# Slot attention: key norms from moments kept earlier, keys scaled on GpSimd, and a new order of the work in a unit

## The chip, the cores and the metric

The kernel runs on one core of one Trainium2 chip. The metric is the time of one execution in microseconds of device time: the median of three runs was 2927.72 us (2922.83 to 2932.64). All data are float32.

## What is computed

A block of six stages in a row on 4096 tokens of width 128 (128 batches of 32), each with its own layer norm and a residual sum: cross-attention to a context, linear attention, soft experts, slot attention, rotary attention, a routed MLP. The change touches the first, for a by-product, and the fourth. The context `P` has 257 rows of 128 per batch and is the same in both.

```
# slot attention; slots: 32 per batch, P: 257 rows per batch
Pn = P * rsqrt(mean(P * P, -1) + 1e-6) * input_norm_w
k_proj, v_proj = Pn @ Wk.T, Pn @ Wv.T
for _ in range(3):
    sn = slots * rsqrt(mean(slots * slots, -1) + 1e-6) * slot_norm_w
    scores = einsum('bkd,bmd->bkm', sn @ Wq.T, k_proj) * 128 ** -0.5
    attn = softmax(scores, axis=-2)
    attn = attn / (sum(attn, -1, keepdims=True) + 1e-6)
    updates = einsum('bkm,bmd->bkd', attn, v_proj)
    slots = gru_cell(updates, slots, ...)      # gates r, z and a candidate n
# cross-attention: xn = (x - mean(x)) * rsqrt(var(x) + 1e-5) over the same rows of P
```

## The kernel before

**The slot stage** (`slot_attention`, L1264) starts with a layer norm of the residual into `slots`, beside which SP loads the weights. A short set-up block multiplies weight matrices on TensorE and folds the norms' weights into them (L1306 to L1321). Then `slot_rounds` (L1333) does the three rounds.

The 128 batches go in 8 groups of 16. A group takes 6 units: 3 rounds of two halves of 8 batches, 256 columns of slots each; 48 units in all. Unit u makes the scores and the softmax of its half, and in the same unit the gates of unit u-1 are made; so a half's slots are ready (`slots_ready`) one unit after its attention, in time for its next round, two units on. Each unit also prepares 2 or 3 batches of keys of the next group (`coming`, L1434; the last group has none to prepare), in one of two buffers `keys[p]`.

Every engine has its own queue, written out by hand in the functions named `unit`; the queues meet only through semaphores. In the kernel before:

- SP loads raw keys into 4 buffers, 2 transfers a batch (L1466, L1468), and reuses a buffer after `keys_ready`.
- ScalarE squares the raw keys with running sums (`squares`, L1614); GpSimd adds the epsilon and takes the power -1/2 (`key_norm`, L1484 and L1488); VectorE scales the keys (`scale_keys`, L1701), three passes a batch; TensorE turns them (`turn_keys`, L1513) and ScalarE copies them out (`keep_keysT`, L1621).
- For the slots, VectorE squares (L1744), TensorE projects the raw slots (L1552) and takes the mean of the squares (L1556), VectorE adds the epsilon (`keep_mean`, L1748), GpSimd takes the power (L1495), and ScalarE multiplies the scores with it as it copies them out of PSUM (`keep_scores`, L1625). Scores come in two halves of four batches that share one PSUM bank (`scores`, L1521), and are turned (`turn_scores`, L1528).
- Softmax over the slots: VectorE takes maximum and difference (`below_max`, L1719 and L1721), ScalarE the exponential (L1629), VectorE sum, reciprocal and share (L1727, L1729, L1734); TensorE mixes (`mix`, L1538), VectorE divides by the mass (`take_update`, L1708 to L1712), TensorE turns the update (L1545) and ScalarE copies it (L1642).
- Gates: TensorE L1577 (r), L1584 and L1585 (z), L1586 (candidate's input), L1595 and L1599 (recurrent products); ScalarE tanh L1650, L1655, L1660 and half of the hidden product L1665; VectorE L1764 to L1784.

TensorE's order in a unit before was: scores of half 0, turn the update of u-1, turn scores 0, scores 1, r, turn scores 1, a key batch, z and candidate, a key batch, mix 0, hidden product, a key batch, recurrent r, mix 1, and then `transform_slots` of u+1, which is the projection and the mean of squares. VectorE's order was: keys, maximum 0, keys, maximum 1, softmax 0, half of the gates, softmax 1 between the rest of the gates, square, update, mean.

**The cross-attention** (`cross_attention_batches`) takes one batch of context per step. VectorE makes mean and variance of each row (L620, L631); GpSimd makes from them the scale (L433, L436) and the shift (L438), three steps ahead; ScalarE normalises (L563), GpSimd multiplies with a row of weights (L445), TensorE turns the keys (L496). VectorE also normalises the probabilities (L641). Row 256 of every batch is normed ahead, from `meanvar` in `cross_attention`.

## Time and profile before

| what | us or share |
|---|---|
| median of three runs | 2927.72 |
| the profiled execution, its own time | 2928.32 |
| its span, first to last instruction | 2926.5 |
| TensorE busy, of the span | 87% |
| VectorE busy | 60% |
| ScalarE busy | 42% |
| GpSimd busy | 24% |
| mean granted TensorE clock | 0.928 |
| slot rounds, loading of the first keys | 1907.5 to 1952.8 |
| slot rounds, the 48 units and the last gates | 1952.8 to 2544 |

A line of the trace in order of time gives the start, the duration, the engine, the line of the kernel, the operation, what it writes and reads, how many instructions are merged in it, and in brackets how long its engine had been idle and what ended that. PE is TensorE, DVE VectorE, ACT ScalarE, POOL GpSimd. The ends of matmuls are modelled. The granted clock is TensorE's, as a share of full speed; the levels are 1.2 and 2.4 GHz.

### The profile page before, as it was taken

The page shows a single profiled execution, that of the slowest core. Times are in us where ns is not written, and L with a number is a line of the kernel's source. Part 1 is how long each engine was busy: PE and PEld are TensorE (multiplying, and loading weights), DVE is VectorE, ACT ScalarE, POOL GpSimd, SP SyncE. Part 2 cuts the span into 40 slices and gives each one's busy share as a digit, 9 for nine tenths or more (in the row PEclk, how much of TensorE's full clock was granted, in tenths as well). Part 3 has the DMA queues.
Part 4 walks back from the last instruction along what each step waited for, and adds up shares of the span by engine and source line. Part 5 has one row for each costly group of instructions (what it writes and reads, how often), then busy time and mean ns, then how long its engine had stood idle before and what let it go on. Part 6 is the DMA issues. An engine that isn't in the chain of part 4 may idle for free. (4 is left out here: it accounts for less than half of the span.)

```text
span 2926.5 us, 81409 instructions
## 1 busy us (share of the span) xinstructions
PE 2560.6 (87%) x31767; PEld 1898.7 (65%) x31767; DVE 1769.6 (60%) x4548; ACT 1243.4 (42%) x3704; POOL 692.5 (24%) x1487
## 2 busy tenths in 40 slices
PE   6999999989999999999999988848887888766668
PEld 4888888844348999999999972325555555423224
DVE  2777777748864444444444425637777777579954
ACT  2777777740003222232232222246666665332236
POOL 1666666610000000000000000032222222056620
PEclk7999999999999999999999997959999989877879
DMA  2111111132000000000000010011111110000000
GB/s 73 33 30 30 32 31 30 31 145 59 1 6 7 9 14 9 14 8 9 14 8 9 12 40 0 8 41 32 31 32 29 31 30 17 8 1 1 0 8 29
DMA packets 87033, 69.64 MB, mean 24 GB/s; under 512 B 5065, under 2 KB 84433, under 8 KB 85713
## 3 DMA queue, kind: packets, MB, share of 16 engines
q1 hardware_dynamic: 86736, 65.34, 7.3%
q8 instruction: 229, 3.75, 0.5%
q14 instruction: 68, 0.55, 0.1%
HBM read 56.93 MB, written 8.26 MB: 22 GB/s over the span
## 5 line engine op out<-in xcount | busy, mean ns | idle before, releaser
L965 ACT COPY a_v_sb<-banks 128x512 f32<-128x512 f32 x256 | 169.0, 660 | 546.9 <-PE banks L892 546.9
L981 DVE SCALAR_TENSOR_TENSOR a_q_sb<-banks,a_ks_sb 128x512 f32<-128x512 f32 x256 | 177.0, 692 | 267.2 <-PE banks L892 267.2
L892 PE MATMUL banks<-a_xnc_sb,xT_sb 128*64 128x128 f32 x4096 | 269.9, 274 | 7.3 <-DMA a_xnc_sb<-a_xn 6.7
L892 PE MATMUL banks<-a_xnc_sb,a_wv_sb 128*64 128x128 f32 x4096 | 268.6, 273 | 0.0
L935 PE MATMUL banks<-a_out_sb,a_wo_sb 64*128 64x128 f32 x4096 | 261.2, 278 | 0.9 <-DVE a_xc_sb L1002 0.9
L935 PEld LDWEIGHTS banks<-a_out_sb,a_wo_sb 64*128 64x128 f32 x4096 | 238.1, 188 | 9.2 <-DVE a_out_sb L991 1.0
L892 PEld LDWEIGHTS banks<-a_xnc_sb,xT_sb 128*64 128x64 f32 x4096 | 233.6, 138 | 10.0 <-issue 8.3
L1071 POOL COPY e_share_sb<-e_weight_sb 128x32 f32<-128x32 f32 (+1 forms) x8 | 1.6, 211 | 989.5 <-SPq L1026 922.3
L892 PEld LDWEIGHTS banks<-a_xnc_sb,a_wv_sb 128*64 128x64 f32 x4096 | 233.9, 137 | 0.0
L769 PE MATMUL banks<-a_xn_sb,a_wk_sb 128*64 128x512 f32 x1024 | 221.7, 596 | 2.4 <-PEq L96 2.4
L786 DVE SCALAR_TENSOR_TENSOR a_acc_sb<-banks,a_acc_sb 128x512 f32<-128x512 f32 x248 | 171.6, 692 | 41.9 <-PE banks L769 41.9
L970 ACT ACTIVATE a_norm_sb<-banks,eps 128x8 f32<-128x8 f32 x256 | 68.6, 268 | 293.8 <-PE banks L926 293.8
L987 DVE RECIPROCAL a_rnorm_sb<-a_norm_sb 128x8 f32<-128x8 f32 x256 | 50.7, 198 | 216.3 <-ACT a_norm_sb L970 216.3
L769 PEld LDWEIGHTS banks<-a_xn_sb,a_wk_sb 128*64 128x64 f32 x1024 | 88.5, 138 | 135.6 <-issue 135.6
L1880 POOL TENSOR_TENSOR r_spread_sb<-r_kT_sb,r_own_head_sb 128x512 f32<-128x512 f32 x128 | 142.9, 1152 | 130.1 <-PE banks L1912 77.9
L445 POOL TENSOR_TENSOR x_keys_sb<-x_xhat_sb,x_g_row_sb 128x256 f32<-128x256 f32 x128 | 142.0, 1110 | 125.1 <-ACT x_xhat_sb L563 79.4
L926 PE MATMUL banks<-a_v_sb,a_q_sb 64*64 64x65 f32 x8192 | 149.8, 221 | 17.2 <-issue 13.7
L991 DVE TENSOR_TENSOR a_out_sb<-banks,a_rnorm_sb 128x512 f32<-128x512 f32 x256 | 163.0, 642 | 0.0
L926 PEld LDWEIGHTS banks<-a_v_sb,a_q_sb 64*64 64x64 f32 x8192 | 132.0, 134 | 34.8 <-DVE a_q_sb L981 16.1
L507 PE MATMUL banks<-x_keysT_sb,x_query_sb 128*128 128x289 f32 x512 | 148.0, 412 | 1.1 <-DVE x_query_sb L649 0.9
L666 DVE COPY x_out_sb<-banks 128x256 f32<-128x256 f32 x128 | 54.3, 425 | 148.7 <-PE banks L527 148.7
L526 PE MATMUL banks<-x_probsT_sb,x_keys_sb 128*128 128x256 f32 x512 | 134.7, 386 | 2.4 <-ACT x_probsT_tail_sb L576 2.2
(281 smaller groups left out, 5403.3 us busy)
## 6 DMA issues: line engine op xcount, KB each, us to landing
x_raw_sb<-ctx SPq DMA_DIRECT2D x128, 128.0 KB, 2.1
s_raw_sb<-ctx SPq DMA_DIRECT2D x128, 86.0 KB
s_raw_sb<-ctx SPq DMA_DIRECT2D x128, 42.5 KB
a_wo_sb<-a_wo SPq DMA_DIRECT2D x2, 2048.0 KB, 31.9
xT_sb<-xT SPq DMA_DIRECT2D x1, 2048.0 KB, 7.7
a_wk_sb<-a_wk SPq DMA_DIRECT2D x1, 2048.0 KB, 9.2
a_x<-xT_sb SPq DMA_DIRECT2D x1, 2048.0 KB, 13.7
a_xn<-a_xn_sb SPq DMA_DIRECT2D x1, 2048.0 KB, 8.2
```

The lines of the kernel that those rows point to most:

```text
L445: pool.tensor_tensor(keys[k][:, :, :], xhat[k % 2][:, :, :], g_row[:, :].unsqueeze(1).to_broadcast([P, 2, D]), ALU.mult).then_inc(media_re ...
L507: pe.matmul(score_bank[f], q[:, f * P:(f + 1) * P], keysT[k % 2][:, score_cols[f]], start=True, stop=True).then_inc(scores_ready, 1)
L526: pe.matmul(mix_bank[k % 2], keys[k][:, t, :], probsT[:, t, :], start=(t == 0), stop=False)
L769: last = pe.matmul(banks[h % 4][r * LD:(r + 1) * LD, :], wk[:, h * LD:(h + 1) * LD], xn[:, r * LROWS + b * CH:r * LROWS + (b + 1) * CH], s ...
L786: dve.scalar_tensor_tensor(mine[:, :], banks[h % 4][:, :], 0.0, mine[:, :], ALU.max, ALU.add).then_inc(k_added, 1)
L892: last = pe.matmul(bank[r * LD:(r + 1) * LD, i * LN:(i + 1) * LN], w[:, h * LD:(h + 1) * LD], xnc[k][:, r, :], start=True, stop=True)
L926: last = pe.matmul(banks[at + r][a * LH:(a + 1) * LH, m * (LH + 1):(m + 1) * (LH + 1)], q[rows, n, :], v[rows, n, :], start=True, stop=True)
L935: last = pe.matmul(y_bank[a][:, 0:LN], wo[rows, j, :], out[k][rows, j, :], start=(j == 0), stop=(j == LH - 1))
L965: act.copy(v[:, :, g * HB:(g + 1) * HB], v_bank[g % 2][:, :].rearrange("p (h n) -> p n h", n=LN)).then_inc(v_kept, 1)
L981: dve.scalar_tensor_tensor(q[:, :, g * HB:(g + 1) * HB], q_bank[g % 2][:, :].rearrange("p (h n) -> p n h", n=LN), 0.0, sums, ALU.max, ALU. ...
L991: dve.tensor_tensor(out[k][:, :, :].rearrange("p j (r s) -> p r j s", r=2)[:, :, :, 4 * g:4 * g + 4], pair_view(first_bank[g % 3])[:, :, : ...
L1880: pool.tensor_tensor(spread[q % 2][:, j, :, :], k, m, ALU.mult).then_inc(spread_ready, 1)
```

## The change

It has three parts. First, the cross-attention keeps the mean and variance of every context row: GpSimd copies them each step into a tile `moments`, and SP stores that at the end of the stage into device memory (`x_moments`). The set-up block of the slot stage reads it back and makes from it all key scales at once (`key_rstd`): the mean of squares is mean² + variance, its power -1/2 is made with Ln and Exp on ScalarE, and two rounds of transposes bring it to the layout of the keys. Second, the keys are no longer squared by ScalarE nor scaled by VectorE: GpSimd scales a batch in one product (`scale_keys`), 86 x 384. Third, the order of a unit changes on all engines: the next unit's projection, mean of squares and first half of the scores are issued before this unit's last mix; the gates of unit u-1 come in one run between the score halves and the softmax; the slots' square goes from VectorE to ScalarE; the mean of squares lies in another PSUM bank, so the first mix waits for it to be read (`mean_kept`).

The diff, cut to its core:

```diff
@@ cross_attention_batches, SP and GpSimd
             run_steps(sp, step, B, U)
+            sp.wait_ge(moments_kept, B)
+            sp.dma_start(core.d["x_moments"], moments[...]).then_inc(moments_stored, 16)
+            sp.wait_ge(moments_stored, 16)
...
                 pool.tensor_tensor(rstd[k % 2][:, :], vareps[:, :], minus_half[:, :], ALU.pow).then_inc(rstd_ready, 1)
+                pool.tensor_copy(moments[:, bass.ds(n, 1), :, :].rearrange("p b t m -> p (b t) m"),
+                                 meanvar[k % 2][:, :, :]).then_inc(moments_kept, 1)
@@ slot_attention, set-up: ScalarE
+                act.preload_act_table_set(LN_EXP_SET)
+                act.wait_ge(msq_ready, 4)
+                act.activation(key_msq[:, :, :], key_msq[:, :, :], ACT.Ln, bias=core.eps6[:, 0:1]).then_inc(log_ready, 1)
...
+                act.activation(key_msq[:, :, :], key_msq[:, :, :], ACT.Exp, scale=-0.5).then_inc(rows_ready, 1)
@@ set-up: VectorE's last two of four passes, after TensorE's two rounds of transposes
+                dve.wait_ge(rows_turned, 1)
+                dve.tensor_copy(key_rows[:, 0:2 * P], banks[2][:, 0:2 * B]).then_inc(rows_kept, 1)
+                dve.wait_ge(cols_turned, 1)
+                dve.tensor_copy(key_rstd[:, :, :], banks[3][0:ST, 0:3 * B].rearrange("p (t b) -> p b t", t=3))
@@ slot_rounds, GpSimd
+        def scale_keys(n, p, b):
+            landed(pool, n, b % R)
+            r = key_rstd[:, bass.ds(n, 1), :].rearrange("p b t -> p (b t)").unsqueeze(2).to_broadcast([ST, 3, D])
+            pool.tensor_tensor(keys[p][:, b, :, 0:D], raw[b % R][:, :, :], r, ALU.mult).then_inc(keys_ready, 1)
         def unit(u, g, i, p):
             if inside(u, UN):
+                invert_norm(u)
+                if i == 0 and inside(u - 1, UN):
+                    pool.wait_ge(mix_ready, 2 * u)
+                for n, b in coming(g, i):
+                    scale_keys(n, 1 - p, b)
@@ TensorE: mix
-            if q == 0 and inside(u - 1, UN):
-                pe.wait_ge(update_ready, u)
+            if q == 0:
+                if inside(u - 1, UN):
+                    pe.wait_ge(update_ready, u)
+                if inside(u + 1, UN):
+                    pe.wait_ge(mean_kept, u + 2)
@@ TensorE: the unit as it is after
+        def first_scores(u, g, i, p):
+            if i == UG:
+                g, i, p = g + 1, 0, 1 - p
+            if i == 0:
+                pe.wait_ge(keysT_ready, g * GB + GB)
+            pe.wait_ge(query_kept, u + 1)
+            scores(u, i, p, 0)
...
+                scores(u, i, p, 1)
+                turn_scores(u, 0)
                 turn_update(u - 1)
+                turn_scores(u, 1)
+                pe.matmul(z_bank, hh_w[:, 1, :], ...)        # recurrent z
                 pe.wait_ge(updT_ready, u)
                 pe.matmul(r_bank, in_w[:, 0, :], updT[:, :], ...)
                 pe.matmul(z_bank, in_w[:, 1, :], updT[:, :], ...)
                 pe.matmul(xn_bank, in_w[:, 2, :], updT[:, :], ...)
+                turn_keys(first of the coming)
                 pe.wait_ge(tanh_r_ready, u)
                 pe.matmul(hn_bank, hh_w[:, 2, :], sl, ...).then_inc(hn_ready, 1)
+                pe.wait_ge(hn_kept, u + 1)
+                pe.matmul(r_bank, hh_w[:, 0, :], sl, ...)
+                transform_slots(u + 1, g, i + 1)
+                turn_keys(second)
                 mix(u, i, p, 0)
                 turn_keys(third, where there is one)
+                first_scores(u + 1, g, i + 1, p)
                 mix(u, i, p, 1)
@@ ScalarE: the unit as it is after, by function
+   keep_scores 0, keep_scores 1, copy of updT, tanh_r, exponentials 0, tanh_z, exponentials 1, cand,
+   keep_keysT first, half_hn, square_slots(u + 1), keep_query(u + 1), keep_keysT the others
@@ VectorE: the unit as it is after, by function
+   below_max 0, below_max 1, the whole of the gates of u - 1 (to slots_ready), softmax 0,
+   keep_mean(u + 1), softmax 1, take_update
```

## Rows read from the trace of the kernel before

**Rows 1.** Busy time by engine, the slot rounds' units; clock, DMA share, GB/s last

```profile
1952.80:2544.00 591.20, 480.24 (x4659) 306.39 (x4657) 440.50 (x1343) 351.34 (x1266) 152.76 (x272) 0.91 0.09 26
```

**Rows 2.** Timeline of TensorE, the projection L1552 of three units in a row

```profile
2066.17 0.70 PE L1552 MATMUL banks<-s_slots_sb,s_qk_w_sb 128*128 128x256 f32 x2
2077.14 0.70 PE L1552 MATMUL banks<-s_slots_sb,s_qk_w_sb 128*128 128x256 f32 x2
2088.89 0.70 PE L1552 MATMUL banks<-s_slots_sb,s_qk_w_sb 128*128 128x256 f32 x2
```

**Rows 3.** Timeline of all engines, one unit with two new batches

```profile
2210.62 0.87 PE L1538 MATMUL banks<-s_keys_sb,s_attn_sb 86*32 86x129 f32 x24
...
2211.42 0.70 PE L1552 MATMUL banks<-s_slots_sb,s_qk_w_sb 128*128 x2
...
2211.95 0.42 DVE L1712 TENSOR_TENSOR s_update_sb<-banks,s_rmass_sb 128x256 f32<-128x256 f32 x1
...
2212.49 0.16 DVE L1748 TENSOR_SCALAR s_mean_sq_sb<-banks 128x2 f32<-128x2 f32 x1
...
2213.68 0.48 ACT L1625 ACTIVATE s_score_sb<-banks,s_srstd_sb 128x258 f32<-128x258 f32 x1 [0.18 <-POOL s_srstd_sb L1495]
...
2214.21 0.53 PE L1528 MATMUL banks<-ident_sb,s_score_sb 128*86 128x128 f32 x3 [0.44 <-ACT s_score_sb L1625]
...
2214.67 0.64 PE L1521 MATMUL banks<-s_keysT_sb,s_query_sb 128*32 128x258 f32 x8
2214.78 0.55 DVE L1719 TENSOR_REDUCE s_big_sb<-banks 86x12 f32<-86x384 f32 x1 [1.49 <-PE banks L1528]
...
2215.24 0.70 PE L1577 MATMUL banks<-s_updT_sb,s_in_w_sb 128*128 128x256 f32 x2
...
2216.27 0.39 PE L1513 MATMUL banks<-ident_sb,s_keys_sb 86*128 86x86 f32 x3
...
2216.97 0.59 PE L1585 MATMUL banks<-s_updT_sb,s_in_w_sb 128*128 128x256 f32 x2
...
2217.40 0.59 PE L1586 MATMUL banks<-s_updT_sb,s_in_w_sb 128*128 128x256 f32 x2
2217.54 0.54 DVE L1727 TENSOR_REDUCE s_total_sb<-s_less_sb 86x12 f32<-86x384 f32 x1
...
2217.65 0.52 ACT L1629 ACTIVATE s_less_sb<-s_less_sb 86x384 f32<-86x384 f32 x1 [0.20 <-DVE s_less_sb L1721]
2218.08 0.45 ACT L1655 ACTIVATE s_tanh_z_sb<-banks,s_half_b_sb 128x256 f32<-128x256 f32 x1
...
2218.37 0.55 DVE L1734 TENSOR_TENSOR s_attn_sb<-s_less_sb,s_rtotal_sb 86x384 f32<-86x384 f32 x1
...
2221.67 0.87 PE L1538 MATMUL banks<-s_keys_sb,s_attn_sb 86*32 86x129 f32 x24
```

**Rows 4.** Timeline, cross-attention: VectorE's L641 and GpSimd's L445 in two steps

```profile
300.51 0.74 DVE L641 TENSOR_TENSOR x_probs_sb<-x_probs_sb,x_rtotal_sb 128x578 f32<-128x578 f32 x1
300.52 1.31 POOL L445 TENSOR_TENSOR x_keys_sb<-x_xhat_sb,x_g_row_sb 128x256 f32<-128x256 f32 x1 [0.92 <-POOL x_shift_sb L438]
...
304.77 0.73 POOL L445 TENSOR_TENSOR x_keys_sb<-x_xhat_sb,x_g_row_sb 128x256 f32<-128x256 f32 x1 [0.92 <-POOL x_shift_sb L438]
```

**Rows 5.** Durations of the rotary stage's product on GpSimd, ns: shortest, median, longest

```profile
L1880 POOL TENSOR_TENSOR r_spread_sb<-r_kT_sb,r_own_head_sb x128: 1038/1046/1578, 2579.5 to 2799.3; 128x512 f32<-128x512 f32 x128
```

**Rows 6.** Timeline: the last key batch ahead of the first unit, and its scores

```profile
1949.45 0.31 ACT L1614 ACTIVATE s_junk_sb<-s_raw_sb 86x128 f32<-86x128 f32 x1 [1.07 <-DMA s_raw_sb<-ctx]
...
1951.73 0.67 DVE L1701 TENSOR_SCALAR s_keys_sb<-s_raw_sb,s_krstd_sb 86x128 f32<-86x128 f32 x3 [1.79 <-POOL s_krstd_sb L1488]
...
1956.11 1.09 PE L1521 MATMUL banks<-s_keysT_sb,s_query_sb 128*32 128x258 f32 x8 [1.39 <-ACT s_query_sb L1633]
```

**Rows 7.** Cross-attention: a GpSimd copy's durations; who waited for whom (total, times, longest)

```profile
L426 POOL COPY x_keysT_sb<-x_tailT_sb x384: 208/213/217, 58.0 to 598.2; 128x33 f32 x168, 128x33 f32<-128x33 f32 x24
ACT x_xhat_sb L563 <- POOL x_shift_sb L438: 11.3, 1, 11.3
```

More of the change, by code:

```diff
@@ L350, in cross_attention_batches @@
         eps = sb("eps", [P, 2])
+        moments = sb("moments", [P, B, 2, 2])
         negmax = [sb(f"negmax{k}", [P, 2]) for k in range(2)]
@@ L1571, in unit @@
             if inside(u, UN):
-                turn_scores(u, 0)
-                scores(u, i, p, 1)
+                turn_scores(u, 1)
             if inside(u - 1, UN):
+                pe.matmul(z_bank, hh_w[:, 1, :], slots[:, bass.ds(at(g, i - 1), HS)], start=True, stop=False)
                 pe.wait_ge(updT_ready, u)
                 pe.matmul(r_bank, in_w[:, 0, :], updT[:, :], start=False, stop=True).then_inc(r_ready, 1)
-            if inside(u, UN):
-                turn_scores(u, 1)
-                pe.wait_ge(mean_kept, u + 1)
-                for n, b in news[:1]:
-                    turn_keys(n, 1 - p, b)
-            if inside(u - 1, UN):
-                pe.matmul(z_bank, hh_w[:, 1, :], slots[:, bass.ds(at(g, i - 1), HS)], start=True, stop=False)
                 pe.matmul(z_bank, in_w[:, 1, :], updT[:, :], start=False, stop=True).then_inc(z_ready, 1)
@@ L1587, in unit @@
             if inside(u, UN):
-                for n, b in news[1:2]:
+                for n, b in news[:1]:
                     turn_keys(n, 1 - p, b)
-                mix(u, i, p, 0)
                 sl = slots[:, bass.ds(at(g, i), HS)]
@@ L1610, in _, with square_slots @@
     def _(act):
-        def squares(n, k):
-            landed(act, n, k % R)
-            for t in range(3):
-                last = act.activation(junk[:, t, :], raw[k % R][:, t, :], ACT.Square,
-                                      accum_out=sumsq[k % R][:, t:t + 1])
-            last.then_inc(sumsq_ready, 1)
-            act.wait_ge(sumsq_ready, n + 1)
+        def square_slots(u, g, i):
+            act.wait_ge(cleared, 1)
+            if inside(u - 2, UN):
+                act.wait_ge(slots_ready, u - 1)
+            if inside(u - 1, UN):
+                act.wait_ge(msq_ready, u)
+            act.activation(sq[:, :], slots[:, bass.ds(at(g, i), HS)], ACT.Square).then_inc(sq_ready, 1)
         def keep_keysT(n, p, b):
@@ L1651, in unit @@
             if inside(u, UN):
-                exponentials(u, 1)
+                exponentials(u, 0)
             if inside(u - 1, UN):
@@ L1655, in unit @@
                 act.activation(tanh_z[:, :], z_bank, ACT.Tanh, scale=0.5, bias=half_b[:, 1:2]).then_inc(tanh_z_ready, 1)
-            for n, b in news[1:2]:
-                keep_keysT(n, 1 - p, b)
+            if inside(u, UN):
+                exponentials(u, 1)
             if inside(u - 1, UN):
@@ L1696, in _ @@
         ins.then_inc(cleared, 1)
-        def scale_keys(n, p, b):
-            dve.wait_ge(krstd_ready, n + 1)
-            for t in range(3):
-                last = dve.tensor_scalar(keys[p][:, b, t, 0:D], raw[b % R][:, t, :], krstd[b % R][:, t:t + 1],
-                                         float(D) ** 0.5, ALU.mult, ALU.mult)
-            last.then_inc(keys_ready, 1)
         def take_update(u):
@@ L1765, in unit @@
                                          ALU.mult).then_inc(reset_done, 1)
-                sl = slots[:, bass.ds(at(g, i - 1), HS)]
-                dve.wait_ge(tanh_z_ready, u)
-                dve.tensor_scalar(new_share[:, :], tanh_z[:, :], -0.5, 0.5, ALU.mult, ALU.add)
                 dve.wait_ge(reset_done, u)
```

166 lines of the change are left out of this document (78 added, 88 removed).

## The prediction

> **What bounds the kernel now.** I first read the busy time of the stretch that the change rewrites, the slot rounds [rows 1]. In 591.20 us TensorE is busy 480 us and VectorE 440 us, and the granted clock is 0.91: no engine is full, so the stage is limited by what waits for what. Then I read the spacing of the one matmul that each unit issues once, L1552, which projects the next unit's slots [rows 2]. From 2066.17 to 2077.14 a unit with two new batches takes 10.97 us; from 2077.14 to 2088.89 one with three takes 11.75 us. There are 48 units: seven of the eight groups have 4 units with three new batches and 2 with two (28 and 14); the last group has none (6 units, priced here like those with two).
>
> Third, one unit in order of time [rows 3]. It starts where the last mix (L1538) starts, at 2210.62, and ends at the next one of that kind, at 2221.67. VectorE does not get its first turned scores (L1719) before 2214.78, 4.16 us in. On that way lie: the projection behind the mix (2211.42), the mean square taken by VectorE (until 2212.65), GpSimd's power, and the scaled copy of scores at 2213.68, which the trace says waited for GpSimd. From 2214.78 on VectorE is nearly always occupied until its second softmax releases the next last mix (2221.67). So **a unit is a hole of 4.2 us and a VectorE run of 6.8 us.** The change attacks the hole.
>
> **The change part by part.**
>
> *Units reordered.* The scores' first half, the projection, the mean square and its power of unit u+1 move ahead of unit u's last mix; the gates of u-1 run as one run between score halves and softmax. I walk one unit, t = 0 at the start of the last mix of unit u-1, with durations of [rows 3] and 0.05 us per hand-over between engines (L1528 at 2214.21 follows a copy that ended at 2214.16).
> TensorE: a mix takes 0.80 (L1538 to L1552), so the second score half starts at 0.80 and takes 0.57 (L1521 to L1577); turned first scores 1.37 to 1.90 (0.53, the next follows after 0.46). The update is ready at 1.75 (L1712 ends 2212.37), is turned at 1.83, and the second scores at about 2.29 to 2.82. Four gate products follow at 0.43 each, each ending 0.59 after its start (L1585, L1586): the recurrent part of z at 2.75, r at 3.18 to 3.77, z to 4.20, the candidate's to 4.63.
> VectorE: two pairs below the maximum, each 2 x 0.55 and a gap of 0.04: from 1.94 to 3.09, then to 4.24 (TensorE's 2.82 is in time).
> ScalarE, at one instruction per 0.43 (L1629 to L1655): tanh of r at 3.82 to 4.30 (0.48, as L1625), exponentials 4.25, tanh of z 4.68, exponentials 5.11, candidate 5.54 to about 6.06 (0.52, as L1629).
> VectorE: the reset product at 4.35 and the sum after it end by 5.3, before the candidate; two more products of 0.42 (as L1712) end at 6.98: slots ready. The first softmax takes 1.38 (L1727 start to L1734 end), so to 8.36.
> TensorE: the projection waits for the slots and for the recurrent r product, which ScalarE's key copy and halved hidden product release at about 6.8: it starts at 7.23. From its start to the kept mean are 1.23 (L1552 at 2211.42, L1748 ends 2212.65): 8.46. The first mix waits for that mean, which is a **new wait**, and starts at 8.51; queued behind it are the last key turn, the next scores and the last mix. It is free at 9.31; next scores 0.57: 9.88, where the last mix starts. VectorE's second softmax ends 1.38 after 8.44, at 9.82: in time. A third batch turned in between costs 0.39 (L1513): 10.27.
> So a unit goes from 10.97 to 9.88 (1.09 less) and from 11.75 to 10.27 (1.48 less): 28 x 1.48 + 20 x 1.09 = **63.2 us less**. What is late next is that VectorE run, now 7.9 us long, behind a hole of 2.
> The unpriced unknown is the square, now ScalarE's over 256 columns: 0.31 (L1614, 128 columns) to 0.52 (L1629, 384 columns) [rows 3, 6]. It runs beside the projection (7.23 to 7.93), so either end hides.
>
> *Group edge.* First scores of a new group now wait, ahead of the last mix, for the copy of the last key turned just before: 0.39 to turn, 0.43 to 0.48 to copy, hand-overs, less what stood there. I take 0.6 seven times: **+4.1 us**; between 0 and 7 x 1.0.
>
> *Keys scaled on GpSimd.* Gone from VectorE are three L1701 passes a batch (0.67 in all), from ScalarE three squares with their sums, from GpSimd the add and power; GpSimd gains one product of 86x384. No such row exists. GpSimd's 128x256 product L445 took 0.73 alone [rows 4], its 128x512 L1880 at least 1.04 [rows 5]; 384 columns lie between, taken 0.9 (ends 0.73 and 1.58, L1880's longest). Three of them, with hand-overs about 3.1 us, run from about -0.1 (after the power, and behind VectorE's last softmax pass, see the lock below) to about 3.0. The first turn that needs one stands at 4.5 on TensorE, and needs only the first. Cost nothing, cover over 3 us. SP's loads now wait for GpSimd in place of VectorE, no later. If that cover were gone, each batch's lateness would stand before TensorE's turn one for one.
>
> **Lock.** In the cross-attention GpSimd's L445, issued 0.01 us behind VectorE's L641 (both inputs in SBUF), took 1.31 us, and 0.73 where it came first [rows 4]: it stood still for the 0.74 us of L641 less its own start-up. A product on GpSimd and a two-input VectorE operation exclude each other. In the walk GpSimd's first product falls due near the second softmax's last pass (two SBUF inputs; starts at 9.27). The power needs 1.03 from the kept mean to its consumer (L1748 to L1625), the softmax 0.83 from its start to that pass (L1727 to L1734): VectorE arrives first by 0.1 to 0.2 us, and GpSimd waits. That margin is thin; it makes the rival below.
> The Trainium skill's page "SBUF — State Buffer", section "Who interferes with whom", says the same in general: the pair of ports that VectorE and GpSimd share is an exclusive lock, and the one issued first keeps it for its whole instruction. The trace agrees with 1.31 against 0.73 us. By it the sum is 63 us where VectorE is first and about 25 where it is last.
>
> *Key norms.* GpSimd copies four numbers per step of the first stage, about 0.21 (nearest row a copy of 33 columns). ScalarE waited for GpSimd's shift once in the stage, at its start [rows 7], so nothing is late; if the cover were gone, 128 x 0.21 = 27 us. The store waits on SP for moments whose last comes some steps before the stage ends: hidden. The set-up block gains a chain of four VectorE passes at 0.41 to 0.55, two ScalarE ones at about 0.5, two rounds of transposes (0.53, twice that at the half clock of this block) and six hand-overs: about 4.9 us and small ones, of which 2 lie beside the present block: **+3.3 us**, between +2 and +5. Before the first unit, from a load's landing at 1949.45 to the scaled batch at 1952.40 are 2.95 us [rows 6]; now 0.9 and a hand-over, and ScalarE's squares no longer stand before the first scores (1956.11): **-2.9 us**, between -1.5 and -4. The loads themselves, not the engines, set the 2.4 us per batch there, so no more is gained.
>
> **Sum.** -63.2 + 4.1 + 3.3 - 2.9 = -58.7 us. The profiled execution took 2928.32 us (span 2926.5); the median of the runs is 2927.72, so 2869.6 and 2869.0: I say 2869.
>
> **The rivals.**
> *Walk holds (forecast), 0.58.* Own range 2845 to 2885: a hand-over more or less on each of 48 units is 2.4 us, and some ten sit on the path; the clock's dips, which lengthen single units, can shrink or stay.
> *TensorE dips less and hand-overs overlap, 0.12.* 0.3 us a unit more: 14 us, 2855, down to 2838. For it: the same scores took 1.09 at the half clock of the start [rows 6] and 0.64 in rows 3, and the stage's mean clock is 0.91. Against: a pause for the hidden product remains at 5.3 to 6.8.
> *GpSimd takes the lock first, 0.14.* The second softmax's last pass then waits 0.9 in the 42 units with new keys: +38 us, 2907. It decides if the power ends 0.2 us earlier than walked, ahead of the softmax's last pass.
> *The new wait only replaces the old, 0.08.* If slots, projection, mean and first mix take 1.2 us longer than walked, a unit stays as it was: 2869 + 48 x 1.2 = 2927. For it: the chain is serial and crosses four engines. Against: the softmax of the first half runs beside it.
> *Slower, 0.08.* If GpSimd's products run past 4.35 into the gates, each of them holds up one of the four two-input operations there by its own length, 0.9: 28 x 2.7 + 14 x 1.8 = 101 us on the path, more than the 59 gained: 2970. It decides when the three products end over 4.4 us after they start, some 1.5 each. Against: the held-up L445 took 1.31 [rows 4]. For it: L1880's 1.58 [rows 5].
>
> **How the numbers follow.** Faster by over 0.3% (about what a measurement of this kernel can tell from no change) is 0.58 + 0.12 + 0.14 and a little of the fourth: 0.85; within, 0.07; slower, 0.08. The range takes the first three: 2838 to 2907.
>
> **What would show it.** In the profile after: L1552's successors spaced at 9.9 and 10.3 us; the first turned scores' maximum 2 us behind the last mix; VectorE's run of 7.9; GpSimd's product at 0.9 to 1.3 and never the releaser of a key turn; the first mix released by the kept mean. A second-softmax pass well over 0.55, or TensorE idle before key turns, would show the lock or the slower rival; a first mix that waits over a microsecond for the mean, the fourth.

## The result, and the profile after

The changed kernel takes **2847.89 us** (median of 4 runs, 2847.61 to 2848.98) where the kernel before took 2927.35 us beside it: a ratio of 0.9728, 95% interval 0.9713 to 0.9742, or 79.5 us less. I had said 2869, 58.7 us less. The sign and the range hold; the saving is 21 us larger than its sum. The profiled execution took 2848.98 us, with a span of 2847.2 us and a mean granted clock of 0.932.

To see where the 21 us lie I cut both spans at the same points: the set-up block's first instruction, the first load of raw keys, TensorE's first scores (1956.11 in [rows 6], now 1960.90), VectorE's mass (L1708 before, L1737 after; the first thing that follows a unit's last mix) of the fourth and of the last unit, and the end. The busy time by window of the changed kernel, between the fourth and the last mass (columns as in [rows 1]):

```profile
2003.81:2458.07 454.26, 382.97 (x4252) 275.02 (x4244) 343.51 (x880) 236.36 (x583) 118.62 (x143) 0.94 0.11 30
```

and that of the kernel before between its own two:

```profile
2007.35:2536.29 528.94, 431.89 (x4266) 275.97 (x4266) 402.87 (x1230) 317.89 (x1144) 138.82 (x247) 0.93 0.09 26
```

| stretch | forecast, us | measured, us |
|---|---|---|
| before the set-up block (begins 1905.00, now 1904.82) | 0 | -0.2 |
| set-up block, to the first load (3.31, now 6.50) | +3.3 | +3.2 |
| first load to the first scores (47.80, now 49.58) | -2.9 | +1.8 |
| first scores to the mass of the fourth unit (51.24, now 42.91) | -3 x 1.23 = -3.7 | -8.3 |
| 44 units (528.94, now 454.26) | -44 x 1.23 = -54.2 | -74.7 |
| last mass to the end (390.21, now 389.13) | -1.2 | -1.1 |
| sum | -58.7 | -79.3 |

The 1.23 is the forecast's 63.2 - 4.1 us over 48 units. The set-up block and the end came out as written. The loading of the first keys and the first units each missed by some 4.7 us, in opposite directions; that they add up to the forecast's -6.6 is luck. The large miss is in **the units**: of the 21 us, 20.5 lie there. In these 44 units VectorE and ScalarE are each relieved (by 59 and 82 us); TensorE issues about as many products (4266, now 4252), is busy 49 us less and stands idle 71 us in place of 97. Its mean clock is 0.93, now 0.94. Where the clock is at its lower level it counts half, so by these rounded values some 74 us of the stretch were at that level before and 55 us after, an estimate.

The loading got slower, not faster. VectorE's first scaled batch of keys before (its sixteenth, at 1951.73, is in [rows 6]):

```profile
1915.01 0.68 DVE L1701 TENSOR_SCALAR s_keys_sb<-s_raw_sb,s_krstd_sb 86x128 f32<-86x128 f32 x3 [6.73 <-POOL s_krstd_sb L1488]
```

and after, GpSimd's first and sixteenth and the first scores:

```profile
1916.03 0.82 POOL L1529 TENSOR_TENSOR s_keys_sb<-s_raw_sb,s_key_rstd_sb 86x384 f32<-86x384 f32 x1 [56.41 <-DMA s_raw_sb<-ctx]
...
1957.76 0.82 POOL L1529 TENSOR_TENSOR s_keys_sb<-s_raw_sb,s_key_rstd_sb 86x384 f32<-86x384 f32 x1 [1.96 <-DMA s_raw_sb<-ctx]
...
1960.90 1.09 PE L1565 MATMUL banks<-s_keysT_sb,s_query_sb 128*32 128x258 f32 x8
```

That is 36.72 / 15 = 2.45 us a batch before and 41.73 / 15 = 2.78 after, 5.0 us more over 15 batches, and GpSimd waits for the load each time. In the order-only kernel below, where VectorE scales the keys, the pace is 2.79 as well (1916.82 to 1958.63), so GpSimd's product is not the reason; why the loads come more slowly, no run here shows. The first units, from the first scores to the fourth mass, before and after:

```profile
1956.11:2007.35 51.24, 42.65 (x375) 26.37 (x376) 34.11 (x104) 28.91 (x105) 12.49 (x24) 0.76 0.10 30
1960.90:2003.81 42.91, 35.60 (x396) 24.75 (x396) 30.56 (x72) 22.09 (x52) 14.53 (x18) 0.89 0.15 40
```

TensorE's clock was lower there before (0.76) than after (0.89), which the forecast had not priced.

One unit in order of time, answering to [rows 3]. t = 0 is 2222.01, the start of the last mix; it comes again at 2231.82:

```profile
2222.01 0.87 PE L1585 MATMUL banks<-s_keys_sb,s_attn_sb 86*32 86x129 f32 x24
...
2222.70 0.63 PE L1565 MATMUL banks<-s_keysT_sb,s_query_sb 128*32 128x258 f32 x8
...
2223.84 0.55 DVE L1748 TENSOR_REDUCE s_big_sb<-banks 86x12 f32<-86x384 f32 x1
...
2223.92 0.41 PE L1592 MATMUL banks<-ident_sb,s_update_sb 128*128 128x128 f32 x2
...
2224.17 0.49 PE L1572 MATMUL banks<-ident_sb,s_score_sb 128*86 128x128 f32 x3
...
2224.50 0.60 PE L1626 MATMUL banks<-s_slots_sb,s_hh_w_sb 128*128 x2
...
2224.93 0.59 PE L1628 MATMUL banks<-s_updT_sb,s_in_w_sb 128*128 128x256 f32 x2
...
2225.56 0.47 ACT L1694 ACTIVATE s_tanh_r_sb<-banks,s_half_b_sb 128x256 f32<-128x256 f32 x1 [0.82 <-PE banks L1628]
...
2225.93 0.51 ACT L1678 ACTIVATE s_less_sb<-s_less_sb 86x384 f32<-86x384 f32 x1
...
2226.35 0.46 ACT L1699 ACTIVATE s_tanh_z_sb<-banks,s_half_b_sb 128x256 f32<-128x256 f32 x1
...
2226.70 0.51 ACT L1678 ACTIVATE s_less_sb<-s_less_sb 86x384 f32<-86x384 f32 x1
...
2227.12 0.50 ACT L1704 ACTIVATE s_cand_sb<-s_cand_in_sb,vecs_sb 128x256 f32<-128x256 f32 x1
...
2228.18 0.42 DVE L1789 SCALAR_TENSOR_TENSOR s_slots_sb<-s_old_twice_sb,s_new_share_sb 128x256 f32 x1
...
2228.30 0.70 PE L1639 MATMUL banks<-s_slots_sb,s_hh_w_sb 128*128 x2 [1.22 <-ACT s_half_hn_sb L1711]
...
2228.84 0.59 PE L1599 MATMUL banks<-s_slots_sb,s_qk_w_sb 128*128 x2
...
2229.88 0.16 DVE L1768 TENSOR_SCALAR s_mean_sq_sb<-banks 128x2 f32<-128x2 f32 x1
...
2230.19 0.87 PE L1585 MATMUL banks<-s_keys_sb,s_attn_sb 86*32 86x129 f32 x24
...
2231.82 0.85 PE L1585 MATMUL banks<-s_keys_sb,s_attn_sb 86*32 86x129 f32 x24
```

The hole of 4.16 us ahead of VectorE's first maximum is now 1.83 (2223.84), from there VectorE runs to the second softmax, and the order of events is the walk's. But each event is earlier than the walk put it, by 0.46 us at the end (9.81, walked 10.27). And TensorE has one pause left, 1.22 us ahead of L1639.

The second thing to see is that units aren't alike. Starts of the projection (L1599) are spaced 9.32 to 9.41 us with two new batches and 9.72 to 9.79 with three, 10.3 to 10.4 at a group's edge; but in two stretches (1980 to 2092 and 2343 to 2393) 13 units take 9.98 to 10.0, whatever they prepare (the others there are two edges and one unit of 12.52), and outside them about every fifth unit takes 12.5 or more. The first kind is the lock. GpSimd's product and VectorE's share pass, by timeline, in a unit of either stretch:

```profile
2044.33 2.71 POOL L1529 TENSOR_TENSOR s_keys_sb<-s_raw_sb,s_key_rstd_sb 86x384 f32<-86x384 f32 x3
2044.35 1.22 DVE L1763 TENSOR_TENSOR s_attn_sb<-s_less_sb,s_rtotal_sb 86x384 f32<-86x384 f32 x1
...
2221.40 0.56 DVE L1763 TENSOR_TENSOR s_attn_sb<-s_less_sb,s_rtotal_sb 86x384 f32<-86x384 f32 x1
...
2221.47 1.17 POOL L1529 TENSOR_TENSOR s_keys_sb<-s_raw_sb,s_key_rstd_sb 86x384 f32<-86x384 f32 x1
```

Where GpSimd starts 0.02 us ahead, the pass takes 1.22 us instead of 0.55; where VectorE is 0.07 ahead, the product takes 1.17. The Trainium skill's page "SBUF — State Buffer", section "Who interferes with whom", has this as a lock that the first issued holds for its whole instruction. These rows agree to within 0.13 us: strictly one behind the other, the pass would take 1.35 us in the first unit (0.82 - 0.02 + 0.55) and the product 1.30 in the second (0.55 - 0.07 + 0.82).

Who comes first goes by groups of units. By the kernel (`run_steps`, L61) the groups 3 to 6 run on every engine as two turns of a loop, and the groups 1, 2, 7 and 8 are written out. In the loop GpSimd has a register operation ahead of each of its 64 products (4 groups of 16 batches); its durations in ns, and its first and last start:

```profile
L1529 POOLq FUSED_REGOPS  x64: 52/55/61, 2086.9 to 2321.5; - x64
```

These 0.05 us are over half of the 0.09 between 0.02 us ahead and 0.07 behind, and the passes are long in the groups 1, 2 and 7 and in none of the loop. No run takes the operation away, so this cause is argued from where it stands and how long it is.

The second kind is the clock. The busy time of a long unit's first 6.8 us, and of the unit before it (granted clock is the third value from the end):

```profile
2113.14:2119.90 6.76, 6.76 (x75) 4.71 (x76) 2.58 (x8) 2.00 (x5) 2.61 (x3) 0.52 0.13 37
2103.41:2110.20 6.79, 6.67 (x88) 4.65 (x88) 4.98 (x14) 3.68 (x10) 3.40 (x4) 1.00 0.16 44
```

The clock is at its lower level nearly throughout (0.52), and TensorE has no pause in that stretch: the same work takes longer. Three more units of 10.65 to 10.85 us are at the lower level for a shorter time (0.84 on average).

Three more readings of after. By timeline, the set-up block's first product, its last pass and the first load behind it; then a group's edge, and in the last row a pause of TensorE for which the trace has no releaser. That last one is in the 25th unit, the first of the loop's second turn:

```profile
1904.82 0.46 PE L1327 MATMUL banks<-s_wk_sb,s_wq_sb 128*128 128x128 f32 x2 [2.43 <-PEq L96]
...
1909.60 0.55 DVE L1375 COPY s_key_rstd_sb<-banks 86x384 f32<-86x384 f32 x1 [0.96 <-PE banks L1336]
...
1911.32 0.28 SPq L1511 DMA_DIRECT2D s_raw_sb<-ctx  x1
...
2207.75 0.64 PE L1565 MATMUL banks<-s_keysT_sb,s_query_sb 128*32 128x258 f32 x8 [0.54 <-ACT s_keysT_sb L1670]
...
2211.98 0.79 PE L1565 MATMUL banks<-s_keysT_sb,s_query_sb 128*32 128x258 f32 x8 [2.92 <-issue]
```

The durations of GpSimd's product (shortest, median, longest), and who waited for it (us, times):

```profile
L1529 POOL TENSOR_TENSOR s_keys_sb<-s_raw_sb,s_key_rstd_sb x128: 817/824/1181, 1916.0 to 2386.6; 86x384 f32<-86x384 f32 x128
...
  PE banks L1557: 38.7, 16
```

The product takes 0.82 us alone; TensorE's key turns waited for it 16 times, the 16 batches of the prologue, whose loads set the pace, and in no unit.

In the cross-attention, the group of GpSimd's new copy:

```profile
L443 POOL COPY x_moments_sb<-x_meanvar_sb 128x4 f32 (+1 forms) x128 | 23.8, 186 | 0.0
```

ScalarE's only wait for GpSimd's shift (total, times, longest), answering to [rows 7]:

```profile
ACT x_xhat_sb L571 <- POOL x_shift_sb L446: 11.4, 1, 11.4
```

and the stage's last addition by timeline:

```profile
616.61 0.35 DVE L679 SCALAR_TENSOR_TENSOR xT_sb<-banks,x_vo_b_sb,xT_sb 128x128 f32<-128x128 f32 x1 [2.15 <-PE banks L492]
```

Its counterpart before, L671, started at 617.43. The copy is hidden.

### The profile page after: what moved, and what is told of

Same layout as the page of the kernel before. It is cut to its first block and busy times, and to the rows that moved or that the text cites. A ratio compares the mean times of both kernels' runs of the same rounds, so it can differ in the third digit from the quotient of the medians.

```text
span 2847.2 us, 80024 instructions
## 1 busy us (share of the span) xinstructions
PE 2506.4 (88%) x31772; PEld 1897.8 (67%) x31772; DVE 1698.0 (60%) x4122; ACT 1139.3 (40%) x2989; POOL 677.8 (24%) x1487
## 5 line engine op out<-in xcount | busy, mean ns | idle before, releaser
L453 POOL TENSOR_TENSOR x_keys_sb<-x_xhat_sb,x_g_row_sb 128x256 f32<-128x256 f32 x128 | 141.0, 1102 | 125.5 <-ACT x_xhat_sb L571 79.5
L1529 POOL TENSOR_TENSOR s_keys_sb<-s_raw_sb,s_key_rstd_sb 86x384 f32<-86x384 f32 x128 | 114.6, 915 | 104.3 <-DMA s_raw_sb<-ctx 86.5
```

The lines of the kernel that those rows point to most:

```text
L453: pool.tensor_tensor(keys[k][:, :, :], xhat[k % 2][:, :, :], g_row[:, :].unsqueeze(1).to_broadcast([P, 2, D]), ALU.mult).then_inc(media_re ...
L1529: pool.tensor_tensor(keys[p][:, b, :, 0:D], raw[b % R][:, :, :], r, ALU.mult).then_inc(keys_ready, 1)
```

## The experiments

Three questions. Which part of the change brings the gain? What do the lock and the half clock cost? Where was the walk wrong? In the diffs the lines that only carry names are left out.

**Order only, keys only.** The two big parts, each alone. First the new order with the products on VectorE:

```diff
@@ GpSimd, unit
-                for n, b in coming(g, i):
-                    scale_keys(n, 1 - p, b)
@@ VectorE, unit
+            for n, b in news[:-1]:
+                scale_keys(n, 1 - p, b)
             if inside(u, UN):
                 below_max(u, 0)
+                for n, b in news[-1:]:
+                    scale_keys(n, 1 - p, b)
                 below_max(u, 1)
```

> The changed kernel, but each batch's keys are scaled on VectorE, with one 86x384 product a batch at the places where the old kernel had its three passes; GpSimd keeps only the power of the query's norm. The new order of the units and the key norms from the moments stay. Theory: in the changed kernel VectorE hardly pauses from its first maximum to its second softmax pass (below-max pairs, reset product and softmax follow each other without a gap), so in the new order every product costs its own 0.55 us: 112 x 0.55 = 62 us on top of 2848, less about 10 us of softmax passes that no longer meet GpSimd: about 2900. Rival: the order of the units alone carries the gain and the products still fit beside other work: 2850 to 2860.

Measured: 2906.43 us (2900.12 to 2914.25), ratio 0.9907 (0.988 to 0.9935). Second, the units of the kernel before on TensorE, ScalarE and VectorE, with the moments, the set-up and GpSimd's product of the new one:

```diff
@@ VectorE, unit of the kernel before
-            for n, b in news[:-1]:
-                scale_keys(n, 1 - p, b)
...
-                for n, b in news[-1:]:
-                    scale_keys(n, 1 - p, b)
@@ ScalarE: squares(n, b) and its calls are gone
@@ GpSimd: unit of the changed kernel
```

> The changed kernel's key norms from the moments and its key product on GpSimd, with the old order of the units on TensorE, ScalarE and VectorE. Theory: in the old order two of a unit's three scalings lie in the 4.2 us hole at the unit's start and cost nothing, and the one between the two maxima costs its 0.67 us: 42 x 0.67 = 28 us less than 2927, so about 2900; together with the other kernel of this call the two parts alone would then save about 27 each, and about 25 of the 79 us would come only from both together. Rival: the second maximum waits for TensorE's turned scores anyway, and the old order alone sets the time: 2920 to 2930.

Measured: 2904.11 us (2899.99 to 2906.72), ratio 0.9904 (0.9886 to 0.9921). Both came out within 7 us of the theory, and both rivals are out. Alone, the parts save 0.9 to 1.0% each, together 2.7%: some 25 of the 80 us need both (0.8%). With keys only, regular units take 10.8 to 11.0 us whether they prepare two batches or three, so the third batch's 0.78 us is gone but the hole is not. With order only, the hole is gone, but VectorE, which has hardly a gap left from its first maximum to its second softmax, carries the products, and TensorE waits longer. TensorE's group for L1627 (after's L1639) and VectorE's for the product, order only:

```profile
L1627 PE MATMUL banks<-s_slots_sb,s_hh_w_sb 128*128 (+1 forms) x90 | 34.5, 468 | 77.8 <-ACT s_half_hn_sb L1699 77.8
...
L1725 DVE TENSOR_TENSOR s_keys_sb<-s_raw_sb,s_key_rstd_sb 86x384 f32<-86x384 f32 x104 | 54.7, 546 | 3.0 <-issue 3.0
```

That is 77.8 us over 45 units, 1.73 a unit instead of 1.22. Regular units are at 10.3 and 10.8, and 18 others are longer than 11.9 us, against 5 after the change (the 25th unit, below, left out in both). So part of the 62 us came as half clock, not as VectorE's own time.

**The lock away, and the pause filled.** One wait on GpSimd keeps its products behind the share pass; and, separately, two products on TensorE fill its pause.

```diff
@@ GpSimd, unit
                 if i == 0 and inside(u - 1, UN):
                     pool.wait_ge(mix_ready, 2 * u)
+                elif inside(u - 1, UN):
+                    pool.wait_ge(attn_ready, 2 * u)
```

> The changed kernel with one more wait on GpSimd: the unit's key products start only after VectorE's second softmax pass of the unit before, so the two never meet. Theory: about 15 of the 96 passes took 1.23 us instead of 0.55, and these units were spaced 9.98 instead of 9.3 to 9.8, so 15 x 0.68 = 10 us less: 2838. Rival: the stretches in which the pass is long have no units at half the clock, and with the pass short they get one of them (2.8 us extra) every five units: 2 to 3 more of them give back 6 to 8 us, 2844 to 2846, no difference that counts.

Measured: 2848.48 us (2837.5 to 2853.71), ratio 0.9702 (0.9676 to 0.9727): not told apart from the changed kernel. The rival holds. VectorE's passes, durations of all 96:

```profile
L1765 DVE TENSOR_TENSOR s_attn_sb<-s_less_sb,s_rtotal_sb x96: 553/553/556, 1965.3 to 2458.6; 86x384 f32<-86x384 f32 x96
```

None meets GpSimd any more, the 13 units at 9.98 are gone, and 9 units are longer than 11.9 us instead of 5. In this execution, what the lock had cost, the clock took. It was the slowest of the four (2853.71); at 2.8 us a unit the 16 us between it and the fastest (2837.5) would be some six such units, an estimate, so their number need not be the same in every execution.

```diff
@@ TensorE, unit, ahead of the wait for hn_kept
+                if inside(u - 1, UN):
+                    pe.wait_ge(less_ready, 2 * u + 1)
+                    for _ in range(2):
+                        pe.matmul(turned_bank[0][:, 0:HS], in_w[:, 0, :], updT[:, :], start=True, stop=True)
                 pe.wait_ge(hn_kept, u + 1)
```

> The changed kernel with two additional products on TensorE in each unit (of the update with the gate weights, into a bank that is free then, never read), placed in its pause of 1.2 us before the recurrent product of r. The result is the same; the work is more. Theory: the units of 12.5 us and more in which TensorE's granted clock falls to half follow from TensorE's pauses; with the pause filled they vanish: six of them, 2.8 us each and one of 5, about 19 us less: 2830. Rival: the pause has nothing to do with it, the two products fit into it (0.86 of 1.2 us) and the time stays at 2848; or they make the clock fall more often, 2855 and up.

Measured: 2836.57 us (2833.5 to 2838.74), ratio 0.9672 (0.9656 to 0.9688). No unit but the 25th is longer than 10.5 us, so the half-clock units are gone, as the theory said; the saving is 11 us, not 19: five units of 2.8 us make 14, and the 25th, which I had counted among them, grew by 3 (17.86, it was 14.83). The passes stay as long as they were.

**Both, and half the filling.**

> Both edits of the two kernels before together: GpSimd's key products wait for VectorE's second softmax pass, and TensorE's pause before the recurrent product of r is filled with two additional products that nothing reads. Theory: each edit hid the other's gain; with no half-clock units left and no long pass, a group of six units is 10.3 + 9.4 + 9.8 + 9.7 + 9.3 + 9.7 = 58.2 us throughout; the filled kernel still had some three groups with 9.99 in five units, 2.0 us more each: 6 us less than 2837, so 2830. Rival: the half-clock units come back once the passes are short, whatever fills the pause: 2840 to 2848.

Measured: 2827.0 us (2825.11 to 2828.37), ratio 0.9653 (0.9636 to 0.967); 3 us under the theory; the rival is out. From the fourth on all units are regular but the 25th (18.96). Its window over the same 44 units:

```profile
2000.75:2434.73 433.98, 402.01 (x4428) 291.85 (x4420) 335.18 (x880) 236.53 (x583) 110.34 (x144) 0.99 0.11 31
```

and TensorE's group at the pause:

```profile
L1645 PE MATMUL banks<-s_slots_sb,s_hh_w_sb 128*128 128x256 f32 (+1 forms) x96 | 33.6, 431 | 18.1 <-ACT s_half_hn_sb L1717 18.1
```

The granted clock is 0.99 where it was 0.94. With one product in place of two (`range(1)`):

> As the kernel before in this call, but with one additional product in the pause instead of two, so that 0.8 us of it stay. Theory: the pause's length decides whether the granted clock falls, and half the filling leaves part of the ten half-clock units: 2835 to 2843. Rivals: any product there is enough, 2830; or 0.8 us of pause are as bad as 1.2, 2848.

Measured: 2823.95 us (2821.95 to 2829.16), ratio 0.9649 (0.9631 to 0.9668). The first rival holds: one product is enough. Its pause:

```profile
L1645 PE MATMUL banks<-s_slots_sb,s_hh_w_sb 128*128 128x256 f32 (+1 forms) x96 | 33.6, 431 | 38.4 <-ACT s_half_hn_sb L1717 38.4
```

which is 0.80 us a unit, and from the fourth on no unit but the 25th is longer than 10.7 us. The two kernels beat the change by 0.7 and 0.8%.

**The same work outside the pause.** To tell a shorter pause from mere work, the one product stands behind the first mix instead:

```diff
                 mix(u, i, p, 0)
+                if inside(u - 1, UN):
+                    pe.matmul(turned_bank[1][:, 0:HS], in_w[:, 0, :], updT[:, :], start=True, stop=True)
                 for n, b in news[2:]:
```

> The changed kernel with the key products behind the second softmax pass, and one additional product on TensorE (nothing reads it) that is placed behind the first mix of each unit, where TensorE has no pause; the pause of 1.2 us before the recurrent product of r stays open. It does the same work as the kernel with the half-filled pause (2824). Theory: what took the half-clock units away there was the shorter pause; here the pause stays, so about nine such units stay, 2.8 us each, and the product adds 0.2 to 0.43 us to a unit that has it on its path: 2850 to 2865. Rival: more work on TensorE, wherever it stands, keeps the clock up: 2824 and 10 to 20 us for the product on the path, 2834 to 2844.

Measured: 2851.9 us (2847.24 to 2864.76), ratio 0.9731 (0.9698 to 0.9764). The time is in the theory's band, but not quite for its reason: regular units are 9.97 and 10.20 us (0.65 and 0.48 more, I had put 0.2 to 0.43), and 4 half-clock units remain, not nine. The pause is what it was:

```profile
L1641 PE MATMUL banks<-s_slots_sb,s_hh_w_sb 128*128 (+1 forms) x84 | 29.4, 431 | 50.9 <-ACT s_half_hn_sb L1715 50.9
```

50.9 us over 42 units, 1.21. The profiled execution was the slowest of the four (2864.76). So the same work at this other place leaves such units, and in the pause it ended them; other places weren't tried.

**The other side of the lock.** A small write ahead of the second share pass lets GpSimd always go first.

```diff
                 softmax_sum(u, 1)
+                dve.memset(late[:, :], 0.0).then_inc(late_set, 1)
+                dve.wait_ge(late_set, u + 1)
                 softmax_share(u, 1)
```

> The changed kernel with one small write on VectorE (a tile that nothing reads) and its hand-over, before each second softmax pass, about 0.1 us, so that GpSimd's key product comes first in every unit that has both. Theory: the pass takes 1.2 us in some 35 units, each of them 9.98 to 10.1 us long, 2 us a group more than without; in exchange no units at half the clock, as in the stretches of the changed kernel where the passes were long: 2845 to 2850, and the price of losing the lock is 0.3 to 0.7 us a unit where my forecast put 0.9. Rival: the half-clock units stay as they are and the long passes come on top: 2856 to 2862.

Measured: 2850.38 us (2847.86 to 2851.48), ratio 0.9735 (0.9719 to 0.9751). The passes average 0.78 us (0.66 after the change), some 30 of them long; units with them take 9.98 to 10.16 us, 0.3 to 0.8 more than regular ones. Three half-clock units remain (I had expected none), two fewer than after the change; the time moves by nothing that can be told. Losing the lock in every unit that has both costs little here, beside fewer half-clock units.

**The new wait.** The mean squares in a bank that no mix writes, and no wait for them:

```diff
-    update_bank, msq_bank = banks[7][:, 0:HS], banks[6][:, 3 * P + 16:3 * P + 18]
+    update_bank, msq_bank = banks[7][:, 0:HS], banks[5][:, 3 * P + 16:3 * P + 18]
@@ TensorE, mix
-                if inside(u + 1, UN):
-                    pe.wait_ge(mean_kept, u + 2)
```

> The changed kernel without its new wait of the first mix for the kept mean: the mean squares go to another PSUM bank than the mixes, so the mix needs to wait only for its softmax pass. Theory: the mix is released by VectorE's softmax pass, and the wait for the mean cost 1.8 us in all 48 units: 2846 to 2848, no difference. Rival: the mean is what holds the mix, and the wait hides behind the pass in the record only: 0.2 to 0.3 us a unit, 2834 to 2838.

Measured: 2842.03 us (2830.49 to 2845.03), ratio 0.9692 (0.9665 to 0.9719), an interval that just reaches the changed kernel's. Units with two new batches stay at 9.32; those with three take 9.57 instead of 9.72. So the wait costs 0.15 us in such a unit: 2.4 us in the 16 of the loop's groups (in the groups 1, 2 and 7 the lock still sets 9.99), and 4 us in all 28 where the lock is out of the way, as in the next kernel. The rest of the difference lies within the scatter of its runs. It is more than the theory had: the trace after the change puts only 1.8 us down to the mean, as the softmax pass and the mean end within 0.12 us of each other in the unit above. The rival named the right cause, at less than it priced.

All three edits together:

> The changed kernel with three edits: key products after the second softmax pass, one additional product in TensorE's pause, and the mean squares in a PSUM bank of their own without the wait of the first mix. Theory: with the mean apart, units with three new batches were spaced 9.57 instead of 9.72: 28 x 0.15 = 4 us less than the 2824 of the first two edits: 2820, the fastest of all. Rival: the mix that starts earlier only lengthens the pause elsewhere and half-clock units come back: 2824 to 2832.

Measured: 2825.28 us (2820.49 to 2829.1), ratio 0.9637 (0.9622 to 0.9653). Regular units are at 9.32 and 9.57 as expected, and the 44 units take 429.0 us against 432.3 with the first two edits. But the fourth mass comes 6.9 us later in its profiled execution (2005.85, it was 1998.98), and the whole is not to be told from the two kernels without this edit, 2824 and 2827. The time lies in the rival's band; of its reason only a long second unit and one of 10.50 show.

**The kernel before, filled.** Did half-clock units explain why the old units averaged 12.02 us (528.94 / 44) where the forecast walked against 11.43?

```diff
@@ TensorE, unit of the kernel before; one such product ahead of mix 0, one ahead of hn_kept
+                if inside(u - 1, UN):
+                    pe.wait_ge(less_ready, 2 * u + 1)
+                    pe.matmul(turned_bank[0][:, 0:HS], in_w[:, 0, :], updT[:, :], start=True, stop=True)
                 mix(u, i, p, 0)
```

> The kernel before the change, with two additional products on TensorE in each unit that nothing reads: one in its pause of 0.76 us before the first mix, one in its pause of 0.56 us before the recurrent product of r. Theory: from the fourth unit on the old units took 12.02 us on average, where the two that the prediction walked against took 10.97 and 11.75 (11.43 by their counts); the difference is units in which the granted clock is at half, and these follow from the pauses. Filled, the mean falls to about 11.5: 44 x 0.5 = 22 us less, about 2905. Rival: the pauses left (0.44 and 0.31 us at the unit's start) or something else bring the half clock: no difference, 2922 to 2932; or the products delay the mix: 2935 and up.

Measured: 2923.24 us (2921.85 to 2927.8), ratio 0.9977 (0.9965 to 0.9988): 7 us, a third of the theory. TensorE's wait ahead of the first mix fell from 32.6 to 12.4 us in sum, yet 11 of the 44 units still take 12.7 to 13.2 us, and the 25th grew from 15.28 to 18.81. Part of the question has another answer: in the loop's groups the old units take 11.06 and 11.88 us at the full clock, some 0.1 more than the two that the forecast walked against, which lie ahead of the loop. Two pauses, for the score copy and the query, were left open; whether they hold these units up was not tried, and stays open.

## Why the prediction was right, and where it failed

- **The set-up block and the group's edge:** as priced. +3.2 against +3.3; TensorE stands 0.54 us at an edge, and edge units are about 0.6 longer than their neighbours, the 0.6 taken.
- **The loading ahead of the first unit:** missed, and hidden by luck. The term -2.9 kept the loads at 2.4 us a batch; they came every 2.78, so the first scores are 1.8 us later. The first units saved 8.3 us instead of 3.7, with the clock at 0.89 where it had been 0.76.
- **GpSimd's product:** hidden, as said; 0.82 us where I took 0.9 between 0.73 and 1.58. The Trainium skill's page "GPSIMD Engine Reference", section "3.1 Elementwise — side-by-side cycle accounting", puts a two-input operation at about 2.6 cycles per element; at the page's 1.2 GHz that makes an estimate of 384 x 2.6 / 1.2 = 0.83 us, and the trace agrees at this size. At 256 columns the same estimate gives 0.55 us, where L445 took 0.73 [rows 4].
- **The moments' copy:** hidden, as said; 0.19 us against 0.21, and the stage is no longer.
- **The new wait:** there, and small, as said. It replaces nothing of the old hole: the rival at 2927 is out. So is the slower one: the products end at the latest some 2.7 us after they start, long before the gates' products on VectorE (2226.07 in the unit above).
- **The lock:** the forecast had VectorE first by 0.1 to 0.2 us. It is first by 0.07 in the loop's groups and second by 0.02 in the groups 1, 2 and 7: some 15 of 96 passes ((63.1 - 96 x 0.553) / 0.68) were long, so this rival came true in part. Its price was 0.3 to 0.7 us a unit, not 0.9. The forecast was too certain of a margin that it called thin.
- **The step that failed is the walk through a unit**, the term "10.97 to 9.88 and 11.75 to 10.27". The regular units after it are 9.33 to 9.4 and 9.72 to 9.79. Over the 44 units the forecast's mean, edges included, is 10.19 us; the regular mean, read from the kernel with lock and half clock both removed, is (433.98 - 17.95) / 43 = 9.68 (17.95 is its 25th unit from mass to mass). So the walk is 0.51 us a unit too long, 22 us in all; the miss in these units is 20.5. The walk took TensorE's spacing of 0.46 from a row that had begun after a pause (L1528 at 2214.21, idle 0.44 before), and gave every step of ScalarE the pace of an exponential over 384 columns. By the unit shown: the second scores start at 0.69, not 0.80; TensorE's second turn follows the update's by 0.25 us and z by another 0.33, where the walk set 0.46 each, so z starts at 2.49 instead of 2.75; the four steps of ScalarE from tanh of r (3.55, walked 3.82) to the candidate (5.11, walked 5.54) go at 0.39 instead of 0.43, as the two behind an exponential take 0.42, but the two behind a tanh over 256 columns 0.35 and 0.37. By the slots (6.59, walked 6.98) these had grown to 0.4, and 0.46 by the last mix.
- **What the walk left out cancels.** Beyond regular units, the old 44 cost 528.94 - 44 x 11.43 = 26 us (half clock, the 25th unit, the slower units of the loop) and the new 454.26 - 44 x 9.68 = 28 us (lock, half clock, the 25th unit). That a forecast which takes regular from regular came out is luck here: both sides had as much beside it. The rival "TensorE dips less and hand-overs overlap" (2855 down to 2838) is where the time fell. Its second half carried it, and was worth more than the 0.3 us a unit that I gave it. Its first half is true of the time at the lower clock (about 74 us, now 55), but not of what the regular units leave over, 26 us and 28.

Not settled: what decides whether a unit falls to the half clock. By kernel, TensorE's pause ahead of L1639 per unit and the units over 11.9 us among 47, without the 25th, in the one execution of each that was profiled (those of share first, work outside the pause and mean apart were the slowest of their four):

| kernel | pause, us | long units | median, us |
|---|---|---|---|
| order only | 1.73 | 18 | 2906 |
| share first | 1.22 | 9 | 2848 |
| changed kernel | 1.23 | 5 | 2848 |
| work outside the pause | 1.21 | 4 | 2852 |
| share second | 1.22 | 3 | 2850 |
| mean apart | 1.23 | 3 | 2842 |
| share first, half filled | 0.80 | 0 | 2824 |
| all three edits | 0.80 | 1, the second unit | 2825 |
| filled | 0.38 | 0 | 2837 |
| share first, filled | 0.38 | 0 | 2827 |

The longest pause goes with most of them and a filled one with none or one, but with the same pause their number runs from 3 to 9, and in the stretches where the lock lengthens units to 9.98 us there are almost none. The count leaves out units that were at the lower level for a shorter time, from the fourth unit on none to five in each kernel from share first down. The pause is one condition; what else decides, something in the unit's length or in where the pause falls, wasn't found.

## What to carry to other kernels

When a change removes a hole and another relieves the engine that the hole was hiding, price them together: alone each gave a third of the gain here. Take the pace of an engine's back-to-back instructions only from rows that don't begin after a pause, and for each instruction from one of its own size; compare a walked unit with the mean over many units, not with two quiet neighbours. After tightening an order, look at TensorE's longest regular pause. Here two products that nothing reads, put into it, were worth 0.4%, and one together with the wait that takes the lock away 0.8%; that wait alone, against what looked like the obvious loss, was worth nothing that can be told. Where two engines meet within 0.1 us, compare the loop's turns with the written-out ones: here who was first went with a register operation of 0.05 us.

## What the runs showed of the hardware that I had not expected

- TensorE's granted clock fell to the lower level (0.52 on average from 2113.14 to 2119.90) in a kernel whose longest regular pause on it is 1.2 us, and additional work that shortens the pause to 0.8 us brought the mean over the 44 units from 0.92 (share first) to 0.99 (share first, half filled).
- Removing a stall can gain nothing: with the long share passes gone, the time stayed at 2848 us, and in the execution that was profiled long units went from 5 to 9.
- Who takes the lock turned on a few hundredths of a microsecond (0.02 in one unit, 0.07 the other way in another) and stayed the same through whole groups: VectorE was first in the loop's groups, where GpSimd has a register operation of 0.05 us ahead of each product.
- In the 25th unit TensorE stood 2.92 us with no wait that the trace shows, in the changed kernel, and that unit is the longest of the 44 in every kernel here (15.28 us before the change, 14.83 after, up to 18.96 with the pause filled). It is the first of the loop's second turn, so the loop's jump back is a possible cause, which no run tested. It is part of both times.
